# A decoder layer on eight cores: split fp16 projections, a VectorE program without per-block skips, and paired head groups in the second attention

**Trace summary.** The page is one execution under the profiler, slowest core; times in us unless marked ns, Lnnn a source line. Parts: engine busy times, 40 slices in busy tenths (PEclk is TensorE's granted clock), DMA queues, the critical chain, the costliest instruction groups (busy, mean ns, idle before and its releaser), DMA issues.

```text
span 414.7 us, 8973 instructions; the slowest of 8 cores (410.3 to 414.7 us)
## 1 busy us (share of the span) xinstructions
PE 376.3 (91%) x3490; PEld 158.1 (38%) x3490; DVE 150.2 (36%) x467; ACT 300.4 (72%) x369; POOL 87.1 (21%) x181
## 2 busy tenths in 40 slices
PE   6878989789999999999988999999999999997972
PEld 2343333223232433223322234454454455545441
DVE  3772443511413520243203021222226543432755
ACT  1217767497969899888899999889887897780040
POOL 7104352124032104011030304121101033201010
PEclk9989999899999999999999999999999999999997
DMA  6567563200253120125103342420100000000000
GB/s 154 146 184 190 180 179 100 64 14 0 80 127 89 41 77 0 40 77 147 32 31 129 69 132 84 128 48 8 40 9 2 8 2 9 2 27 2 0 2 29
DMA packets 35413, 27.78 MB, mean 67 GB/s; under 512 B 10897, under 2 KB 34578, under 8 KB 35346
## 3 DMA queue, kind: packets, MB, share of 16 engines
q1 hardware_dynamic: 35362, 27.12, 24.2%
HBM read 16.63 MB, written 10.49 MB: 65 GB/s over the span
## 4 chain that ended last, share of the span: by engine, by line
PE 72%; ACT 11%; issue 8%; DVE 5%; DMA 3%; POOL 0%; SPq 0%; DVEq 0%; ACTq 0%; POOLq 0%
PE o_ps L977 26%; PE s_ps L960 18%; ACT probs L554 9%; PE aux_ps L1018 8%; PE aux_ps L1027 4%; DMA w_all<-in_w_k 3%; PE s_ps L1183 2%; PE aux_ps L1061 2%; PE aux_ps L1070 2%; PE aux_ps L1116 2%; PE aux_ps L1125 1%; PE aux_ps L1093 1%; PE aux_ps L1098 1%; PE o_ps L1007 1%; PE aux_ps L1007 1%
## 5 line engine op out<-in xcount | busy, mean ns | idle before, releaser
L554 ACT ACTIVATE probs<-s_ps 128x1024 f32<-128x1024 f32 (+3 forms) x312 | 273.3, 930 | 47.2 <-PE s_ps L960 44.8
L977 PE MATMUL o_ps<-probs,v_and_one 128*32 128x256 f32 (+3 forms) x1728 | 150.4, 445 | 0.8 <-POOL probs L490 0.8
L960 PE MATMUL s_ps<-q_stack,k_stack 52*128 52x256 f16 (+3 forms) x864 | 113.6, 307 | 11.9 <-ACT probs L554 10.5
L960 PEld LDWEIGHTS s_ps<-q_stack,k_stack 52*128 52x128 f16 x864 | 33.5, 93 | 142.1 <-ACT probs L554 95.2
L490 POOL TENSOR_SCALAR_AFFINE_SELECT probs<-probs 128x256 f32<-128x256 f32 x128 | 51.0, 408 | 144.4 <-ACT probs L554 143.1
L977 PEld LDWEIGHTS o_ps<-probs,v_and_one 128*32 128x32 f32 x1728 | 40.3, 108 | 42.2 <-issue 23.1
L499 POOL TENSOR_TENSOR e_padded<-v_next,y_padded 128x256 f32<-128x256 f32 (+1 forms) x20 | 12.5, 625 | 127.3 <-DVE y_padded L764 127.3
L1018 PE MATMUL aux_ps<-xn_t,w_all 128*128 128x512 f32 x64 | 34.6, 636 | 0.0
L661 DVE SCALAR_TENSOR_TENSOR parts_sb<-aux_ps,part_scale,parts_sb 128x512 f16<-128x512 f32 x16 | 12.0, 750 | 42.5 <-ACT parts_sb L579 42.2
L749 DVE COPY o_t<-o_ps 128x512 f32<-128x512 f32 (+1 forms) x20 | 11.6, 581 | 34.8 <-PE o_ps L977 34.4
L1027 PE MATMUL aux_ps<-w_all,xn_t 128*128 128x256 f32 x64 | 19.4, 439 | 3.2 <-DVE state L770 3.2
(11 more groups left out here) (122 smaller groups left out, 301.6 us busy)
## 6 DMA issues: line engine op xcount, KB each, us to landing
parts_dram<-parts_sb SPq DMA_DIRECT2D x20, 256.0 KB, 2.5
k_stack<-parts_dram SPq DMA_DIRECT2D x16, 192.0 KB, 3.5
q_stack<-parts_dram SPq DMA_DIRECT2D x16, 192.0 KB, 3.8
parts_dram<-parts_sb SPq DMA_DIRECT2D x20, 128.0 KB, 2.5
x_block<-in_x SPq DMA_DIRECT2D x4, 512.0 KB, 6.8
xn_dram<-xn_block SPq DMA_DIRECT2D x4, 512.0 KB, 5.3
v_next<-xn_dram SPq DMA_DIRECT2D x12, 128.0 KB, 2.7
ka_stack<-parts_dram SPq DMA_DIRECT2D x4, 192.0 KB, 3.9
```

The source lines that it names most:

```text
L554: nc.scalar.activation(pr[:, unit % PRING, half, :, t0:t1], s_ps[:, 2 * half:2 * half + 2, t0:t1], ACT.Exp, scale=exp_scale).then_inc(prob ...
L960: last = nc.tensor.matmul(s_ps[:, 2 * half + odd, at + t0:at + LEN[q]], ks[of, pair, chunk * P:(chunk + 1) * P], qs[of, pair, OFF[q] + t0: ...
L977: last = nc.tensor.matmul(o_ps[PAD * j:PAD * (j + 1), q % 2, t0:LEN[q]], va[:, chunk, v0:v0 + PAD], pr[:, unit % PRING, j // 2, j % 2, at ...
```

**Timings so far.**

| | |
|---|---|
| time, median of 3 runs | 416.83 us (416.51 to 417.22) |
| the profiled execution: its time | 416.42 us |
| span of its slowest core, the one shown | 414.7 us (all cores 410.3 to 414.7) |
| busy in that span: TensorE, ScalarE, VectorE, GpSimd | 376.3, 300.4, 150.2, 87.1 us |
| mean granted TensorE clock | 0.986 |
| chain that ended last | TensorE 72%, ScalarE 11%, "issue" 8%, VectorE 5%, DMA 3% |
| TensorE busy, 121 to 205 us (blocks 2 and 3) | 82.50 of 84.00 us; ScalarE 73.97 |
| TensorE busy, 240 to 375 us (own block) | 130.34 of 135.00 us; ScalarE 114.45 |
| VectorE reduces \|w_all\| at 14.15 us, 1024 of 1536 columns | 1.22 us, on the chain |

**Reference program.**

```python
x = layernorm(x0)
q, k = split(x @ W_attn); v = x
y = softmax(causal(q k^T * scale)) v
e = v[1:] - y[:-1]
qa = -leaky_relu(-q[1:] * scale, 0.02)
ka = sigmoid(0.02 * (x[:-1] @ W_k2) * scale)
y2 = tril(qa ka^T) e, one row later
x1 = x0 + layernorm(y @ W_proj + y2 @ W_proj)
out = x1 + layernorm(swiglu_mlp(layernorm(x1)))
```

**Change tried.** Block 0 is projected as before. For blocks 1 to 3 the normalised tokens and the weights (these once, scaled by powers of two, in the new steps W) are each split into a high and a low fp16 part, high by ScalarE and low by VectorE, and a projection is three fp16 products (high·high, low·high, high·low) instead of one fp32 product. VectorE's program for the usual path runs on from block to block, with the slow path in an else branch, where before each block began with a jump over `maxima`. The padded rows (32 per head, 16 of them used) of y, e, the chunk states, z and W_proj now hold an even and an odd group, in the two halves of 16; y, e, the chunk states and the local products have two copies, one for each parity. So a product with W_proj takes two pairs of groups instead of four groups. Step P of the first half comes in two pieces p and P, and Y in y and Y; step A of most groups comes two units earlier.

```diff
--- before.py
+++ after.py
...
+PRODUCTS = [(0, 0), (1, 0), (0, 1)]
+WPARTS = (2, 1, 0)
...
-    first += [("F", (0, 0)), ("F", (0, 1))] + [("R", (0, i)) for i in range(TPB)]
+    first += [("W", (i,)) for i in WPARTS] + [("F", (0, 0)), ("F", (0, 1))] + [("R", (0, i)) for i in range(TPB)]
...
-            add(q, [(UNITS[q] - 2 + c, "A", (q, c)) for c in range(CPH)])
-            add(q + 1, [(2, "T", (q,)), (4, "M", (q,)), (5, "Y", (q,))] if q < OWN_Q + NG else [(3, "T", (q,)), (5, "M", (q,)), (6, "Y", (q,))])
+            a = UNITS[q] - (2 if q == OWN_Q else 4)
+            add(q, [(a + c, "A", (q, c)) for c in range(CPH)])
+            late = q >= OWN_Q + NG
+            add(q + 1, [(2 + late, "T", (q,)), (4 + late, "M", (q,)), (5 + late, "y", (q,)), (6 + late, "Y", (q,))])
     n = NS - 2
     q = OWN_Q + NG
-    add(q, [(6, "P", (n,)), (6, "E", (n, 0))])
-    add(q + 1, [(0, "E", (n, 1)), (1, "E", (n, 2)), (2, "E", (n, 3)), (4, "E", (n, 4)), (5, "E", (n, 5)), (7, "N", (n,))])
+    add(q, [(7, "p", (n,))])
+    add(q + 1, [(0, "P", (n,))] + [(u, "E", (n, i)) for i, u in enumerate((0, 1, 2, 4, 5, 6))] + [(7, "N", (n,))])
     add(q + 2, [(m + (m > 2), "U", (n, m)) for m in range(NH)])
-    add(q + 3, [(0, "D", (n,)), (0, "Z", (n, 0)), (1, "Z", (n, 1)), (4, "Z", (n, 2))])
+    add(q + 3, [(0, "D", (n,)), (0, "Z", (n, 0)), (1, "Z", (n, 1)), (3, "Z", (n, 2))])
     n = NS - 1
...
-        y = sb("y_padded", [P, TPB, HG, PAD], F32)
-        e = sb("e_padded", [P, TPB, HG, PAD], F32)
+        y = sb("y_padded", [P, 2, TPB, HG, PAD], F32)
+        e = sb("e_padded", [P, 2, TPB, HG, PAD], F32)
...
             xt = sbe("xn_t", [P, KT, BLK], F32)
...
-        am = sb("local_products", [P, CPH, HG, P], F32)
+        xparts = xt[:].rearrange("p k t -> p (k t)").bitcast(F16).rearrange("p (k h t) -> p k h t", k=KT, h=2)
+        am = sb("local_products", [P, 2, CPH, HG, P], F32)
         kas = sb("ka_stack", [ROWS, 2, HPM, HALF], F16)
-        zt = sb("z_t", [P, NG, HALF], F32)
+        zt = sb("z_t", [P, NG // 2, HALF], F32)
...
-                        step_up(pool, "G" if q <= OWN_Q else "Y", q - 1)
-                    nc.gpsimd.tensor_tensor(e[:, 0:k, :, 0:D], vnext[:, q % 2, 0:k].rearrange("p i (j d) -> p i j d", d=D), y[:, 0:k, :, 0:D], ALU.subtract).then_inc(e_ready, 1)
+                    if q > 1:
+                        step_up(pool, "G" if q - 2 < OWN_Q else "Y", q - 2)
+                    nc.gpsimd.tensor_tensor(e[:, q % 2, 0:k, :, place(q)], vnext[:, q % 2, 0:k].rearrange("p i (j d) -> p i j d", d=D), y[:, q % 2, 0:k, :, place(q)], ALU.subtract).then_inc(e_ready, 1)
...
                         if name == "X":
                             n, k = args
                             step_up(act, name, *args)
-                            nc.scalar.copy(xt[:, k], bank).then_inc(done, 1)
+                            if n:
+                                nc.scalar.copy(xparts[:, k, 0], bank).then_inc(xt_hi, 1)
...
-                            nc.scalar.activation(hi_lo[:, s, 0], bank, ACT.Copy, scale=scale_of(s % 2) if name == "S" else KA_UNIT).then_inc(hi_ready, 1)
+                            nc.scalar.activation(hi_lo[:, s, 0], bank, ACT.Copy, scale=KA_UNIT if name == "K" else 1.0 if n else scale_of(s % 2)).then_inc(hi_ready, 1)
+                        elif name == "W":
+                            i, = args
+                            act.wait_ge(scale_ready, 3)
+                            of = slice(i * C, (i + 1) * C)
+                            nc.scalar.activation(wparts[:, 0, :, of], w[:, :, of], ACT.Copy, scale=sc[:, i:i + 1]).then_inc(w_hi, 1)
...
-                    nc.vector.tensor_tensor(y[:, 0:k, :, 0:D], o4[:, :, :, 0:D], inv[:, 0:k].unsqueeze(3).to_broadcast([P, k, HG, D]), ALU.mult).then_inc(done, 1)
+                    at_least(dve, e_ready, q - 1)
+                    if q > OWN_Q + 1:
+                        step_up(dve, "Y", q - 2)
+                    nc.vector.tensor_tensor(y[:, q % 2, 0:k, :, place(q)], o4[:, :, :, 0:D], inv[:, 0:k].unsqueeze(3).to_broadcast([P, k, HG, D]), ALU.mult).then_inc(done, 1)
...
                     if name == "L":
                         norm(*args)
+                    elif name == "X":
+                        n, k = args
+                        if n:
+                            bank, done, use = taken("X", n, k)
+                            dve.wait_ge(xt_hi, KT * (n - 1) + k + 1)
+                            nc.vector.tensor_tensor(xparts[:, k, 1], bank, xparts[:, k, 0], ALU.subtract).then_inc(done, 1)
+                    elif name == "W":
+                        i, = args
+                        of = slice(i * C, (i + 1) * C)
+                        dve.wait_ge(w_hi, WPARTS.index(i) + 1)
+                        nc.vector.scalar_tensor_tensor(wparts[:, 1, :, of], w[:, :, of], sc[:, i:i + 1], wparts[:, 0, :, of], ALU.mult, ALU.subtract).then_inc(w_lo, 1)
                     elif name in ("S", "K", "V"):
                         split(name, *args)
...
+                        return dve.value_load(flag[0:1, args[0]:args[0] + 1], min_val=0, max_val=1)
                     elif name == "R":
...
+                        if q > OWN_Q + 1:
+                            step_up(dve, "Y", q - 2)
+                        nc.vector.scalar_tensor_tensor(am[:, q % 2, c], bank.rearrange("p (j t) -> p j t", j=HG), usc[:], before[:].unsqueeze(1).to_broadcast([P, HG, P]), ALU.mult, ALU.mult).then_inc(done, 1)
                     elif name == "M":
...
-                        if args[0] == GROUPS - NG:
+                        q, = args
+                        z = zt[:, q % NG // 2]
+                        if q == GROUPS - NG:
                             step_up(dve, "P", NS - 2)
-                        nc.vector.tensor_copy(zt[:, args[0] % NG], bank[:, 0:HALF]).then_inc(done, 1)
+                        if q % 2:
+                            step_read(dve, "Y", q - 1)
+                            nc.vector.tensor_tensor(z, z, bank[:, 0:HALF], ALU.add).then_inc(done, 1)
+                        else:
+                            nc.vector.tensor_copy(z, bank[:, 0:HALF]).then_inc(done, 1)
                     elif name == "E":
...
-                    step(name, args)
+                    got = step(name, args)
+                    first_slow = got if name == "B" else first_slow
                 dve.wait_ge(consts_in, 96)
-                for q in range(GROUPS):
-                    n = q // NG
-                    if q % NG == 0 and n < NQ:
-                        dve.wait_ge(flag_ready, n + 1)
-                        slow = dve.value_load(flag[0:1, n:n + 1], min_val=0, max_val=1)
-                        with dve.If(slow > 0):
-                            maxima(n)
-                    for u in range(UNITS[q]):
-                        if u == LAG and q:
-                            o_evac(q - 1)
-                        for name, args in steps_after(FIRST[q] + u):
...
-                o_evac(GROUPS - 1)
-                for name, args in steps_after(ALL):
-                    step(name, args)
+                def groups_of(n, straight):
+                    slow = None
+                    for q in range(NG * n, NG * n + NG if n < OWN else GROUPS):
+                        for u in range(UNITS[q]):
+                            if u == LAG and q:
+                                o_evac(q - 1)
+                            for name, args in steps_after(FIRST[q] + u):
+                                if name != "B":
+                                    step(name, args)
+                                elif straight:
+                                    slow = step(name, args)
+                                else:
+                                    bounded(*args)
...
+                    tail()
...
+                    with dve.If(slow < 1):
+                        after = groups_of(n, True)
+                        if n < OWN:
+                            attention(n + 1, after)
+                        else:
+                            tail()
+                    with dve.Else():
+                        all_with_maxima(n)
+                attention(0, first_slow)
...
                         last.then_inc(mt_up[n], 1)
                     pe.wait_ge(mt_read[n], H)
-                def project(sums, n, groups):
-                    for g in groups:
-                        step_read(pe, "Y", NG * n + g)
+                def project(sums, n, pairs):
+                    for k in pairs:
+                        step_read(pe, "Y", NG * n + 2 * k + 1)
                         for i in range(CPH):
-                            last = nc.tensor.matmul(sums[:, i * C:(i + 1) * C], zt[:, g, i * P:(i + 1) * P], wp[:, g], start=(g == 0 and i == 0),
-                                                    stop=(g == NG - 1), skip_group_check=True)
```

(107 more changed lines are left out.)

64 lines of the change are left out of this document (32 added, 32 removed).

**Forecast.** TensorE was taken to bound the stretches changed, until ScalarE binds. Savings of 14.1 us less 1 us added gave 13 us, of which 10.5 was kept: 406.3 us, range 402 to 411.5 us.

**Effect.** New time over old: 0.9651, so faster.

The changed kernel took 402.14 us (median of 4 runs, 400.68 to 404.16); the kernel before took 416.76 us (416.51 to 417.22). The ratio is 0.9651, 95% interval 0.9601 to 0.9702: 14.6 us less. The profiled execution took 400.68 us, its slowest core spans 399.0 us.

The account below looks back on a forecast made before the run.

Parts of the forecast that it names:

- The split projections: In blocks 1 to 3, three fp16 products replace one fp32 product; saves 0.114 us per 256 columns, 8.2 us in all.
- the cut from 13 to 10.5 us: Of 13 us only 10.5 kept: ScalarE waits little in blocks 2 and 3 and binds on 205 to 240 us.
- The stall behind VectorE's jump over the slow path: At the start of block 1 VectorE stood 3.60 us, TensorE 3.23 behind it; a straight program saves some 3 us.
- The product with W_proj: In the first own half, half of this product falls away, saving 1.8 us.
- The tail: At the end, sums of ka and e wait behind two products with W_proj, not six; saves about 1.1 us.
- The added cost: On the path: half a microsecond for the wider w_all reduction, up to another at block 1 for VectorE's low weight parts.
- The way to the slower side: Six transposed half blocks each cost TensorE a 3.23 us wait for VectorE's low parts: 19 us added, 423 us; slower: 0.06.

**Why the prediction was right, and which of its terms were mis-sized.**

The direction and the mechanism were right: TensorE bounds the kernel, and work taken off it shortened the time from 416.8 to 402.1 us. The main cause is the cheaper projections, three fp16 products in place of one fp32 product: with the fp32 projections put back alone the changed kernel took 411.87 us, so they are 9.7 of the 14.6 us. The size was not right. The forecast was 406.3 us in a range of 402 to 411.5, a gain of 10.5 us; the time lies 0.14 us inside the lower end.

Below, the terms are in stage times. A stage runs from the first exp of one group of heads to the first exp of a later one, each time is the median over the eight cores of a profiled execution, and all stages together are 16.06 us shorter.

- **The split projections were mis-sized.** The forecast took 8.2 us from the rates of long runs (four fp16 products in the time of one fp32 product, three of them needed). With fp32 projections back the stages that hold projections, but for block 0's first group, were 9.65 us longer. The work comes in pieces between scores and values, and a piece of a projection to q or k went from 1.05 to 0.75 us. The rates alone give 2 x 0.432 = 0.86 and 3 x 0.216 = 0.65. (With W_proj, 16 fp32 records of 256 columns took 3.65 us and 4 took 1.06, so each one more took 0.216, and one of 512 columns twice that; 45 fp16 products of 512 columns took 9.71 us.) What is over, 0.19 and 0.10 us, is as long as one weight load of either type (188 and 99 ns on average). That a piece pays its first load in full is read from these numbers and was not isolated. The Trainium skill ("FP8 and Floating Point Precision", section "TensorE Precision Notes") gives true fp32 four passes through the array; the trace agrees, with 0.456 us for an fp32 product and 0.114 for an fp16 one of 256 columns.
- **The step that failed was the cut from 13 to 10.5 us**, made because ScalarE was said to bind soon in blocks 2 and 3. The pieces' gain arrived nearly whole where they stand: 4.30 us in the third block, where 16 pieces give 16 x 0.30 = 4.8. The forecast's own figures left that room: from 121 to 205 us ScalarE was busy for 73.97 of 84.00 us, so idle for 10, and 4.5 us came off the four groups that begin there. ScalarE does bind in the last group of the third block (22.23 of 23.00 us busy, 212.5 to 235.5 us in the kernel before), but that group holds no projection and took 23.10 us before and 23.09 after. So nothing of the gain was there to be lost.
- **The stall behind VectorE's jump over the slow path** was named rightly, and sized low at 3 us. With the jump made short in the kernel before, nothing else changed, 3.80 us went from the first group of block 1. Instruction transfers lie inside the stall where the body is long, and none where it is short. With the long jump put back into the changed kernel the time rose by 6.6 us: 6.24 us more in the same group, where TensorE's wait was longer and the granted clock fell on every core, and 1.27 in block 0, where VectorE's low parts of the tokens then wait behind a second such stall.
- **The product with W_proj** was forecast at 1.8 us, and the two groups that hold it are 1.82 shorter. The agreement is partly luck: on the chain its two pieces took 2 x 1.06 us where one took 3.65, which is 1.53, as each piece pays its start; the rest came with the other changes in these groups. The tail was forecast at 1.1 us for sums of ka and e that need not wait behind six products, and gave 1.08.
- **Not in the sum**: another 1.10 us in the other groups of the own block (0.85 and 0.25). The paired groups, the second copies and the earlier steps A bring it together. None of these was run alone, and nor was the halved product with W_proj; that all of them belong to the own block and the tail is shown, as with fp32 projections or the long jump back these stages keep their new times.
- **The added cost** was put at 1 us, half of it for the wider reduction of the weights, up to half for VectorE's low parts of the weights. Until the first exp the difference was 0.17 us, well inside the spread over cores. The first group of block 0 took 1.26 us more in the median, and up to 12.25 - 8.53 = 3.7 us on a core. VectorE makes the low parts of the weights for 2.06 us there, ahead of the low parts of the tokens; with fp32 projections, and so without low parts, the group took 8.75 us, so 1.04 of the 1.26 go with them. The granted clock was at 1.2 GHz for a part of the stretch on four cores of eight (mean 0.74 or 0.87 from 32 to 45 us), on two before. One cost was not in the forecast: TensorE's idle time ahead of the normalised tokens of block 1 rose from 0 to 0.7 us to 0.7 to 2.7 us by core. It was 0 to 1.8 us with fp32 projections, and at most 0.4 us on six of the eight cores with the long jump put back, where the flag is read at its old place. This points to the early read of the flag, ahead of that normalisation.
- **The way to the slower side**, projections waiting for VectorE's low parts in every block, did not come about: over the whole run TensorE was idle 0.0 to 1.5 us ahead of split projections on the eight cores.

The terms add up: 9.65 + 3.80 + 1.82 + 1.08 + 1.10 = 17.45 us gained, 1.26 + 0.17 given back, 16.02 of the 16.06. Most of them are differences of the same stages and could not fail to. Only the first group of block 1 tests the sum: the short jump took 3.80 us from it in one kernel, fp32 projections gave it 1.19 in the other, and it lost 5.00.

**What to carry to other kernels.**

Where one engine bounds, price a cut by the pieces of its chain, in the place where they run. Before taking something off for a second engine, compare its idle time in the groups that get shorter with what comes off there. An engine that is mostly idle can still hold the bound one by a stall in its control flow: keep the usual path straight, put the rare one behind an else, and look at where "issue" stands in the chain. A new dependency on such an engine makes its old, harmless stalls expensive, so take them away in the same change.

**What was not expected of the hardware.**

- A jump over a long body that is not executed left VectorE idle at the start of block 1 for 2.8 to 4.4 us by core in the kernel before, and for 3.1 to 5.6 us with the jump put back into the changed kernel; a jump over one instruction left 0.43 us. Transfers of instructions, 8 KB each, lie inside the long stalls and not in the short one.
- A short idle time can be paid twice: TensorE's wait behind VectorE's stall cost 1.74 us where it was 1.7 us long and the granted clock stayed at 2.4 GHz, and 4.83 us where it was 3.2 us long and the clock fell to 1.2 GHz for a part of the time behind it.
- Reading the flag right behind the instruction that writes it, just ahead of block 1's normalisation, left VectorE idle for 1.14 us ("issue" ahead of its first statistics at 28.49 us), where 0.15 us lay between the flag (26.89 + 0.20 us) and the statistics (27.24 us) before. At the start of block 1, where the flag had long been written, the read and the short jump together took 0.43 us.
